# Feed forward: three positions of the software pipeline moved against each other

## What was changed

The maxima are transposed at position 8 of the next block in place of 7, the row is made at position 12 in place of 10, and the second product stands 32 + 17 positions behind the first in place of 32 + 15. What hangs on these constants moves with them: on VectorE the scales and the diagonal (MAXT_AT + 1) from 8 to 9 and the addition of the second product to the residual from 14 and 15 to 16 and 17; on ScalarE the copy of the row (ROW_AT + 1) from 11 to 13 and the two rounding instructions from p % 4 == 1 to p % 4 == 3. The number of positions, POS, grows from 303 to 305.

```diff
-LAG = 15
+LAG = 17
 RING = 48
 SLAG = 2
 URING = 4
...
 POS = NS + HC + LAG
 NHB = 4
-XTR_AT, MAXT_AT, ROW_AT = (14, 28), 7, 10
+XTR_AT, MAXT_AT, ROW_AT = (14, 28), 8, 12
```

## What the kernel has to compute

```python
def bit_linear(x, w):                      # x rounded per token, w rounded to -1, 0, 1
    xq = act_quant(x)                      # scale = 127 / max |x| of the token
    wq = weight_quant(w)
    return jnp.einsum('bsd,hd->bsh', xq, wq)

def _L0_ffn_ref(x, w1, conv_w, conv_b, w2):
    h = bit_linear(x, w1)                  # 1024 -> 4096
    h = depthwise_conv1d(h.transpose(0, 2, 1), conv_w, conv_b).transpose(0, 2, 1)
    h = jax.nn.silu(h)
    return bit_linear(h, w2)               # 4096 -> 1024; its scale needs the max over all 4096

x = x + attn_a(layernorm(x))
x = x + ffn(layernorm(x))
x = x + attn_b(layernorm(x))
x = x + ffn(layernorm(x))
```

## Baseline

| | before |
|---|---|
| time, median of 3 runs | 2445.58 us (2440.03 to 2540.79) |
| profiled execution, its own time | 2442.05 us |
| its span, slowest core | 2440.5 us |
| PE busy | 2171.1 us (89%) |
| ACT busy | 1775.4 us (73%) |
| DVE busy | 1550.1 us (64%) |
| POOL busy | 614.9 us (25%) |
| f_h, first product (L1374, both feed forwards) | 540.0 us busy, 4096 matmuls |
| f_y, second product (L1390, both feed forwards) | 506.0 us busy, 2048 matmuls |
| granted TensorE clock, slowest core | 0.961 |

### One profiled run, no edit

One profiled execution on the slowest core, in us unless ns is written; L12 is line 12 of the kernel. 1 busy time (PEld: TensorE's weight loads), 2 busy tenths in 40 slices (PEclk: granted clock), 3 DMA queues, 4 the chain that ended last, 5 costly groups with the idle time before them and its releaser, 6 DMA issues.

```text
span 2440.5 us, 54632 instructions; the slowest of 8 cores (2429.2 to 2440.5 us)
## 1 busy us (share of the span) xinstructions
PE 2171.1 (89%) x17540; PEld 1254.2 (51%) x17540; DVE 1550.1 (64%) x3377; ACT 1775.4 (73%) x2369; POOL 614.9 (25%) x578
## 2 busy tenths in 40 slices
PE   3977888878989999996889999999997989999998
PEld 1433433334656666663445555555553656666663
DVE  2467777754788888872525445544435688888872
ACT  2556778874667777774449999999994567877775
POOL 2231222202322222324222222122112322222322
PEclk9998989979989999999999999999999989999999
DMA  7767666654601111104411000000033621111000
GB/s 199 194 183 214 202 204 202 193 180 147 218 34 53 53 53 44 36 36 137 149 50 47 19 19 19 2 19 2 2 105 111 214 75 53 53 53 45 36 36 35
DMA packets 103000, 227.10 MB, mean 93 GB/s; under 512 B 8130, under 2 KB 57412, under 8 KB 101700
## 3 DMA queue, kind: packets, MB, share of 16 engines
q1 hardware_dynamic: 102724, 223.61, 28.8%
HBM read 181.64 MB, written 41.94 MB: 92 GB/s over the span
## 4 chain that ended last, share of the span: by engine, by line
PE 61%; DVEq 10%; DVE 8%; ACT 7%; issue 7%; DMA 4%; POOL 1%; SPq 1%; ACTq 1%; POOLq 0%
PE f_y L1390 13%; PE f_h L1374 12%; PE s L700 8%; ACT PR L862 5%; PE o0b L722 5%; PE m0b L660 4%; PE s L795 4%; PE s L648 4%; DVEq L1556 3%; PE o1b L722 3%; PE m0a L660 2%; PE o2b L722 2%; DVE T L1554 1%; DMA WU<-w 1%; DMA WST<-wqkv 1%
## 5 line engine op out<-in xcount | busy, mean ns | idle before, releaser
L862 ACT ACTIVATE PR<-s,LC 128x1024 bf16<-128x1024 f32 (+1 forms) x832 | 839.9, 1066 | 162.5 <-PE s L700 126.1
L1374 PE MATMUL f_h<-XQT,W1T 128*128 128x258 bf16 x4096 | 540.0, 277 | 40.2 <-DVE U L1557 32.9
L1390 PE MATMUL f_y<-W2T,HQ 128*128 128x512 fp8e4 x2048 | 506.0, 378 | 11.5 <-ACT HQ L1473 9.7
L1374 PEld LDWEIGHTS f_h<-XQT,W1T 128*128 128x128 fp8e4 x4096 | 399.5, 99 | 193.0 <-issue 60.0
L1447 ACT ACTIVATE T<-f_h,CONVB,CONVP 128x256 f32<-128x256 f32 x512 | 284.4, 556 | 187.6 <-PE f_h L1374 182.6
L700 PE MATMUL s<-QT,KT 64*128 64x512 bf16 (+3 forms) x1664 | 327.0, 388 | 46.6 <-ACT PR L862 43.2
L1508 POOL TENSOR_TENSOR HS<-HS,SB 128x1024 f32<-128x1024 f32 x128 | 253.5, 2012 | 320.7 <-ACT SB L1486 320.7
L1554 DVE SCALAR_TENSOR_TENSOR T<-f_h,CONVP,T 128x256 f32<-128x256 f32 x512 | 244.6, 478 | 123.1 <-ACT T L1447 103.6
L1390 PEld LDWEIGHTS f_y<-W2T,HQ 128*128 128x128 bf16 x2048 | 194.1, 97 | 187.0 <-issue 28.8
L1557 DVE SCALAR_TENSOR_TENSOR U<-f_h,CONVP,T 128x256 f32<-128x256 f32 x512 | 247.5, 483 | 39.0 <-issue 0.9
L1456 ACT ACTIVATE HS<-U 128x256 f32<-128x256 f32 x512 | 219.5, 429 | 44.2 <-DVE U L1557 42.4
(11 more groups left out here) (165 smaller groups left out, 2575.4 us busy)
## 6 DMA issues: line engine op xcount, KB each, us to landing
WU<-w SPq DMA_DIRECT2D x64, 512.0 KB, 5.9
AXIN<-w SPq DMA_DIRECT2D x44, 512.0 KB, 4.9
AXIN<-x SPq DMA_DIRECT2D x24, 512.0 KB, 6.8
WST<-wqkv SPq DMA_DIRECT2D x24, 512.0 KB, 7.9
AXIN<-xb SPq DMA_DIRECT2D x24, 512.0 KB, 4.3
W1T<-w1q SPq DMA_DIRECT2D x8, 1024.0 KB, 13.3
W2T<-w2q SPq DMA_DIRECT2D x8, 1024.0 KB, 7.5
XRES<-xa SPq DMA_DIRECT2D x8, 1024.0 KB, 5.3
```

The lines of the kernel that those rows point to most:

```text
L862: s.activation(free_ap(PR, (n % PRING) * 1024 + r * 128, w), free_ap(SC[n % 2], r * 128, w), AF.Exp, scale=0.125, bias=LC[:, 28 + c % 2:29 ...
L1374: mm = t.matmul(g["f_h%d" % turn_bank(at, ("h", n))][:, 0:XW], W1T[:, d * DH + ch * 128:d * DH + (ch + 1) * 128], XQT[:, x0 + d * XW:x0 + ...
L1390: mm = t.matmul(g["f_y%d" % (2 * k + half)][:], HQ[:, (m % QRING) * TCH + k * 128:(m % QRING) * TCH + (k + 1) * 128], W2T[:, ch * D + half ...
```

## On the chip

About level: a run takes 0.23% more time than it did.

The changed kernel is slower by a quarter of a per cent. Its median is 2449.14 us against 2444.48 us of the kernel before (18 runs each), and the ratio is 1.0023, with a 95% interval of 1.0014 to 1.0031; the interval leaves out runs in which a die was disturbed, the medians don't. The spans of the profiled executions are 2447.1 us after and 2440.5 us before. 2436 us was forecast, with a range of 2424 to 2453 us: the time lies inside the range, on the other side of the kernel before.

What follows compares the result with a forecast made beforehand. TensorE was taken to set the pace in both feed forwards. Diagonal wait -12 us, returning bank waits +6, end -3 and start +1.5 summed to -7.5 us: 2436 us predicted, range 2424 to 2453 us.

Steps and rivals of the forecast that it cites:

- TensorE sets the pace and small stalls are what moves: Both feed forwards: TensorE waits for little else than VectorE; nothing is added or removed, only 14 blocks' small stalls can move.
- The 7.8 us of bank waits: TensorE's waits for a bank of the first product, called VectorE's backlog; apart from +6 us coming back, taken as unchanged.
- The wait for the diagonal goes, -12 us, and half of it comes back, +6 us: TensorE's row: 5.6 and 6.5 us of waits go; half returns as bank waits because VectorE's work shares positions.
- The slack that the prediction gave the row: The row comes one more position after the transposes, about 1.9 us of TensorE work, so its diagonal wait should go.
- The rounding falls beside VectorE's reduction and hides part of its wait for the tap: ScalarE's rounding meets VectorE's 1.21 us reduction; part of VectorE's 31.8 us wait for the first tap should be hidden.
- Two more second products behind the last first product fill the wait of 1.86 us, -3 us: End of each feed forward: they fill TensorE's wait for the rounded chunks, about -1.5 us each.
- Two more positions at the start, 0.4 us each, +1.5 us: Start of the feed forwards: two more positions without a second product cost about 0.4 us each, +1.5 us in both.
- The strongest way to the other side: VectorE limits around the row: all 12 us return, collisions add 1 us per each of 14 blocks; about 2457 us.

## Looking back

### Why the prediction was wrong

**The main cause.** The distance of 17 moves ScalarE's two rounding instructions (2.36 us for four chunks) by two positions, and at position 15 of each block they now stand ahead of the copy of the input's transposes out of PSUM (1.2 us). ScalarE has 4.2 us of work there, where TensorE takes 1.76 us for a position. The copy frees the bank that TensorE needs at position 18, and comes too late for it: TensorE waits 7.6 us in each feed forward, 2.71 us the first time and 0.91 to 1.00 us in each of five blocks. With the input's transposes two positions further on, so that copy and rounding stand apart, and all else of the change kept, both feed forwards took 1079.1 us in place of 1093.0, and the kernel was at 0.9967 of the kernel before (0.9947 to 0.9986), where the change had 1.0023. From the other side: with the distance at 17 and nothing else changed the kernel took 1.0055 of the time before, and 0.9994 when the rounding kept its old positions.

The pile alone does not make the wait. The kernel before has the same 4.2 us at position 29, with the copy out 5.8 us after the transposes began in both cases, and TensorE stands 0.22 us for it. At position 15 it stands 1.0 us, since position 17 carries no second product there and TensorE comes back to the bank after 5.0 and not 6.0 us. With the transposes two positions further on the copy was out after 3.5 us and its bank was asked for after 5.1 us.

A second part is less simple. TensorE's wait for the rounded chunks in the second feed forward rose from 4.7 to 7.9 us. The rise comes from four waits of 1.0 us at position 25, where ScalarE rounds late because it has waited for VectorE (1.88 us), whose additions to the residual, statistics and reductions stand in a row from position 16 on. With copy and rounding apart these waits fell to 0.48 us each, and with the rounding at its old positions they were gone; how the rest divides between the two engines is open. With only the order of copy and rounding turned round nothing was gained (1.0028): the wait for the copy fell from 7.6 to 0.4 us, and the one for the rounded chunks rose from 7.9 to 13.7 us.

**The account.** The runs lead from before to after in three steps, in us for both feed forwards: the second product and the residual later, with the rounding left in place, 1086.8 to 1084.8, -2.0; the multiplications and the rounding moved along, 1084.8 to 1098.5, +13.7; the maxima's transposes and the row later, 1098.5 to 1093.0, -5.5. The sum is +6.2, and the forecast was -7.5.

**TensorE sets the pace and small stalls are what moves.** That was right for the middle. In the start, before there is a second product, VectorE does: between 1958 and 1988 us of the kernel before TensorE stood 9.4 us until VectorE had read a bank. The 7.8 us of bank waits that the prediction took for the second feed forward are those from 1990 us on and leave this start out. One position of TensorE's work was counted as 1.9 us and is 1.76 us.

**The wait for the diagonal goes, -12 us, and half of it comes back, +6 us.** The row's wait did go, but it was never a wait of the row alone. With the row moved one position and nothing else, the first product in its place waited 0.95 us for the same diagonal, where the row had waited 1.06 us, and the kernel became slower, 1.0064 (1.0043 to 1.0085). The fourth use of the banks after the maxima's transposes waits until the diagonal is made, whatever that use is. The slack that the prediction gave the row is not there. In the changed kernel, where the transposes moved too, 2.0 us of the 12.1 us were left, at the first product of position 12, the fourth use. What the two later constants are worth was measured together, 5.5 us on top of the distance of 17 and in both feed forwards, about the net of 6 us that the prediction had, but not by its mechanism: the transposes stand one position later, and TensorE's waits in a block between them and the position behind the row are 1.16 + 0.35 us and a few tenths, where they were 0.22 + 0.93 + 1.06 us. Which of the two constants does it wasn't tried.

**The rounding falls beside VectorE's reduction and hides part of its wait for the tap.** It hid nothing: VectorE waited 33.2 us for the first tap in the second feed forward, 31.8 us before, 49 times in place of 30. This is the step that failed. The prediction looked at what the moved rounding does to VectorE and put at nothing what it does to ScalarE: the list of what moves has the rounding on p % 4 == 3, and the listing of the kernel has the input's copy at position 15, which is such a position. What the sum lacked is the cost of moving the rounding along with the distance, and it measured 13.7 us for both feed forwards (1084.8 to 1098.5), as much as lies between the forecast of -7.5 and the +6.2 us that came. The rest of the sum came near in size: -2.0 us was measured for the later second product where -1.5 us stood for start and end, and -5.5 us for the two later constants where -6 us stood. That is partly luck, since neither came about wholly in the way that was forecast.

**Two more second products behind the last first product fill the wait of 1.86 us, -3 us.** The tail became longer, by 1.4 and 1.5 us. The rounding had moved by the same two positions, so the wait was still 1.74 us, and the two second products came on top. With the rounding left in place that wait was 0.26 us, the wait of 2.15 us that follows it in the tail was gone too, 1.35 us of waits for the residual came, and the tail took 45.8 us, 0.6 us less than before: the step was right for a second product moved away from its rounding, not for both moved together.

**Two more positions at the start, 0.4 us each, +1.5 us.** The start grew by 3.9 and 3.6 us. Of that, 2.6 and 2.3 us went when the copy stood before the rounding, so most of it is the same collision: behind the first position 15 with rounding TensorE waited 2.71 us in one piece. What is left, 1.3 us each, is somewhat over the 0.8 us that were counted.

**The strongest way to the other side** was that VectorE is the limit around the row, with 2457 us. The time did end on that side, but mostly by ScalarE. VectorE had a share: it is part of the chain behind the late rounding, and where ScalarE was relieved it took back 4 us of waits in the second feed forward (8.7 to 12.7 us).

The Trainium skill, "Perfetto Trace Analysis", section "Optimization Strategy", says that a gap which repeats over a stretch on the engine that should be full can mean too few buffers. The gap of 0.91 to 1.00 us behind ScalarE's copy, in five blocks of each feed forward, is one of that kind, and the trace agrees in so far as the wait is for one of four banks. But it went with the same four banks, by having them freed in time.

### What to carry to other kernels

In a software pipeline whose engines take their work in written order, a moved constant moves one piece of work on each of several engines. Lay down for every engine what then stands in the same position, and compare its sum with the time of a position on the engine that sets the pace: here 4.2 us against 1.76 us. Then look when the last result of the pile is needed, since the sum alone does not decide: the same 4.2 us cost 0.22 us a block where TensorE came back for the bank after 6.0 us, and 1.0 us where it came back after 5.0 us.

Before a wait is counted as gained by moving the one who waits, look for who else needs the same event. In a ring of buffers the use that comes a full ring later does, and a wait then only changes its name. A swap of the order inside an overfull position did the same here: 7.2 us of waits went and 5.8 us of others came.

### What the runs showed of the hardware

In the start of a feed forward TensorE is often idle, and its granted clock is lower for a while. Ten us each, kernel before (length, PE busy and instructions, granted clock, share of DMA, GB/s):

```profile
1960.00:1970.00 10.00, 5.65 (x34) 0.83 0.34 121
1970.00:1980.00 10.00, 6.90 (x30) 0.50 0.00 1
...
1990.00:2000.00 10.00, 10.00 (x67) 1.00 0.11 31
```

Between 1970 and 1980 us the clock was at 0.50, its lower level of 1.2 GHz, behind a stretch in which TensorE had been busy for 5.65 of 10 us. The Trainium skill, "TensorE: Matmul & The Clock Gate", Part 1, names the same two levels, 1.2 GHz idle and 2.4 GHz busy. The trace agrees, with 0.50 here and 1.00 from 1990 us on. In the kernel after, the granted clock fell once more behind the wait of 2.71 us for the copy: over the next 3 us it was 0.66, where the kernel before has 1.00 from 1993 to 1996 us (kernel after; length, PE, PEld, DVE, ACT and POOL busy and instructions, granted clock, DMA, GB/s):

```profile
1990.00:1993.00 3.00, 0.39 (x4) 0.10 (x1) 1.60 (x2) 2.83 (x4) 0.45 (x1) 1.00 0.00 0
1993.00:1996.00 3.00, 2.91 (x17) 2.16 (x18) 2.03 (x5) 2.41 (x6) 0.00 (x0) 0.66 0.00 0
```

So a wait at the start can cost more than its own length. The 16 matmuls behind this one took 2.81 us, and the same 16 in a later block 1.95 us. How much of the 3.9 and 3.6 us the clock makes in all wasn't measured by itself.

Unexpected was also how closely the cores agree: the middle of the second feed forward was 397.2 to 397.4 us on all 8 cores before, and 394.9 to 395.4 us after. A stretch between two instructions of the same trace told differences of 1 us, where whole runs of one kernel differ by 7 us and more. One execution of each kernel was traced, so how far a stretch varies from one execution to the next is not shown.
